# Four graph layers on one core: the softmax weights turned by TensorE from fp32 instead of by DMA from two fp16 halves

## The chip, the cores and the metric

The kernel runs on 1 core of one Trainium2 chip. The metric is the device time of one execution in microseconds (us). The cores' engines are called here TensorE (PE in the profile; PEld is its weight load), VectorE (DVE), ScalarE (ACT), GpSimd (POOL) and SyncE (SP, which only issues DMAs here).

## The reference

128 graphs of 64 nodes with 256 features go through four layers; after each one the input is added and the sum is layer-normalised. The change touches layer 2, attention with 8 heads over the 64 nodes of a graph, in which the scores are multiplied by the adjacency:

```python
scores = jnp.einsum('bhqd,bhkd->bhqk', q, k) * SCALE
mask = (adj_matrix + bond_matrix)[:, None, :, :]
scores = scores * mask
attn = jax.nn.softmax(scores, axis=-1)
ctx = jnp.einsum('bhqk,bhkd->bhqd', attn, v)
ctx = ctx.transpose(0, 2, 1, 3).reshape(b, seq_len, EMBED_DIM)
return jnp.einsum('bse,fe->bsf', ctx, Wo) + bo
```

Layer 0 is a hypergraph convolution with a hidden width of 512, layer 1 a gated softmax over nodes, layer 3 an attention with a gate. Everything is float32 at the kernel's borders.

## The kernel before

**Work units.** Four graphs (256 tokens, two tiles of 128 tokens, `TILES = 2`) are one group; there are 32 groups. A matrix product of two fp32 tensors is done as three fp16 products, hi by hi, hi by lo and lo by hi: ScalarE casts a tensor to its hi part, VectorE (or GpSimd) subtracts that from the fp32 tensor and gives the lo part. The function `mm3` issues the three matmuls, so that lines L497, L498 and L499 stand for most of TensorE's work.

**Pipeline.** The work on a group is cut into six streams, `stream0` to `stream5`, each one step later than the one before: in step s, stream k works on group s - k. Streams 0 and 1 are the convolution, 1 and 2 the layer 1, 2, 3 and 4 the attention, 4 and 5 the gated layer. There are 37 steps: 0 to 5 fill the pipeline (head), 6 to 31 are a loop with all six streams, 32 to 36 drain it (tail). Each stream is a generator that yields between its pieces, and tables written out by hand set in what order an engine takes pieces in a step: `ORDER_PE = [1, 2, 3, 3, 5, ...]` means a piece of stream 1, one of stream 2, two of stream 3, and so on; `HEAD_...` and `TAIL_...` hold the steps of both ends. Each engine works through its list in order, and waits on semaphores. SyncE has an order of its own, in which every step ends with `place_v`, `turn_p` and `store` and the next begins with `place_k`.

**Around the change.** In stream 3, TensorE makes the projections k and v (`bD0`, `bD1`), and the scores of one tile at a time from `qh`, `ql` and `Kbd` (L694). SyncE fills `Kbd` by DMA (`place_k`). VectorE masks the scores (`Sm`, L1221) and takes their maximum (`Smx`, L1226), GpSimd subtracts it (`Ssb`, L1423), ScalarE takes the exponential, `E` (L907), and casts it to `Ehl[:, t, 0]`, and VectorE subtracts to `Ehl[:, t, 1]` (L1232). `turn_p` then turns both halves, eight blocks of 128x128 in one transposing DMA per tile (L404), into `PT`. In stream 4 of the next step TensorE multiplies `PT` by `Vbd` (L710) into the PSUM banks `bF0` and `bF1`, VectorE divides by the row sum into `cx`, TensorE turns `cx` into `bF0` with `turn` (L522: four transposes of 128x128 fp32), ScalarE and VectorE split that (`cFh`, `cFl`), TensorE makes the output projection into `bF1`, and VectorE adds the residual (`preF`, L1255). A layer norm follows (`stF`, `mvF`, `veF`, `rsF`), then GpSimd's product with the gate (`xg`, L1437), a further `turn` (L522), the split into `xgFh` and `xgFl`, and the projection that opens stream 5 (`Wqk`).

Of the kernel before, what the change touches and what calls it, by code (L numbers as in the profile page):

```python
# [24 lines left out]
F16 = mybir.dt.float16  # L25
ALU = mybir.AluOpType
# [30 lines left out]
TAIL_POOL = [[4, 1, 1, 1, 5, 1, 1, 3, 3, 2, 4, 4, 2, 3, 4, 1, 5, 5, 5], [4, 5, 3, 2, 4, 2, 4, 3, 4, 3, 5, 5, 5], [4, 3, 3, 5, 3, 4, 4, 4, 5, 5, 5], [4, 5, 4, 4, 4, 5, 5, 5], [5, 5, 5, 5]]

LAST_LAG = 5
SETUP = LAST_LAG + 1  # L60
STEPS = GROUPS + LAST_LAG
SMALL_INPUTS = 10


def build(nc, x, adj, adj_t, mask, mask_col, w1t, b1, gamma, beta, w2t, b2, wqk1t, wv1, wqt, bq, wkt, bk, wvt, bv,
          wot, bo, wqk3t, bqk, wlt, bl, wrt, wd, bd, out):
    ctx = ExitStack()
    with ctx:
        def sb(name, shape, dt=F32):
# [1418 lines left out]
```

## Time and profile before

| | |
|---|---|
| median of 3 runs | 971.67 us (970.76 to 976.43) |
| time of the profiled execution | 971.67 us |
| span in its profile | 969.7 us |
| busy share of TensorE, VectorE, ScalarE, GpSimd | 93%, 84%, 71%, 70% |
| mean granted TensorE clock | 0.985 |

The span is what the profile shows between the first and the last instruction; 2.0 us of the time lie outside it. The busy time of TensorE counts an instruction from its start to a modelled end, and instructions overlap in it, so the distance between starts says more than the duration does.

### The profile page before, as it was taken

The page shows a single profiled execution, that of the slowest core. Times are in us where ns is not written, and L with a number is a line of the kernel's source. Part 1 is how long each engine was busy: PE and PEld are TensorE (multiplying, and loading weights), DVE is VectorE, ACT ScalarE, POOL GpSimd, SP SyncE. Part 2 cuts the span into 40 slices and gives each one's busy share as a digit, 9 for nine tenths or more (in the row PEclk, how much of TensorE's full clock was granted, in tenths as well). Part 3 has the DMA queues.
Part 4 walks back from the last instruction along what each step waited for, and adds up shares of the span by engine and source line. Part 5 has one row for each costly group of instructions (what it writes and reads, how often), then busy time and mean ns, then how long its engine had stood idle before and what let it go on. Part 6 is the DMA issues. An engine that isn't in the chain of part 4 may idle for free.

```text
span 969.7 us, 32948 instructions
## 1 busy us (share of the span) xinstructions
PE 899.4 (93%) x11484; PEld 776.1 (80%) x11484; DVE 810.9 (84%) x2548; ACT 686.4 (71%) x1484; POOL 676.8 (70%) x1009
## 2 busy tenths in 40 slices
PE   3677899999999999999999999999999999998874
PEld 2566787888888888888888888888888888887642
DVE  5677877888889898888888998888888999888752
ACT  2446657777877777787787777787787777786542
POOL 2667656877777777877777777787777777784441
PEclk9999999999999999999999999999999999999987
DMA  8203332433333333333333333333333333333320
GB/s 228 52 10 72 73 77 55 88 90 86 79 95 88 83 90 76 81 90 84 79 90 93 80 92 77 81 86 84 85 83 95 81 90 89 72 69 65 83 45 22
DMA packets 177676, 78.47 MB, mean 81 GB/s; under 512 B 124642, under 2 KB 173284, under 8 KB 177636
## 3 DMA queue, kind: packets, MB, share of 16 engines
q1 hardware_dynamic: 177636, 77.95, 34.6%
q8 instruction: 23, 0.38, 0.2%
q14 instruction: 17, 0.14, 0.1%
HBM read 35.70 MB, written 8.39 MB: 45 GB/s over the span
## 4 chain that ended last, share of the span: by engine, by line
PE 82%; DVE 8%; ACT 3%; POOL 3%; issue 2%; DMA 1%; SPq 1%; POOLq 0%; ACTq 0%; DVEq 0%
PE bank L497 20%; PE bank L499 19%; PE bank L498 19%; PE bank L522 6%; PE bank L694 4%; PE bank L710 3%; PE bank L772 2%; PE bank L748 1%; PE bank L610 1%; PE bank L654 1%; PE bank L754 1%; PE bank L579 1%; PE bank L761 1%; PE bank L608 1%; PE bank L606 1%
## 5 line engine op out<-in xcount | busy, mean ns | idle before, releaser
L1327 POOL TENSOR_TENSOR rFl<-r,rFh 128x512 f16<-128x512 f32 x64 | 74.2, 1161 | 16.2 <-ACT rFh L783 16.1
L497 PE MATMUL bank<-z1h,W 128*128 128x256 f16 x256 | 71.0, 277 | 3.7 <-DVE z1l L969 3.5
L836 ACT ACTIVATE r<-bank,b1c 128x256 f32<-128x256 f32 x128 | 53.3, 469 | 27.3 <-PE bank L499 27.3
L1334 POOL TENSOR_SCALAR veB<-mvB 128x2 f32<-128x2 f32 x32 | 6.1, 192 | 94.6 <-DVE mvB L1076 94.6
L499 PE MATMUL bank<-z1h,W 128*128 128x256 f16 x256 | 70.6, 276 | 0.0
L498 PE MATMUL bank<-z1l,W 128*128 128x256 f16 x256 | 70.6, 276 | 0.0
L498 PE MATMUL bank<-W,rFh 128*128 128x256 f16 x256 | 70.3, 275 | 0.0
L497 PE MATMUL bank<-W,rFh 128*128 128x256 f16 x256 | 70.3, 275 | 0.0
L499 PE MATMUL bank<-W,rFl 128*128 128x256 f16 x256 | 70.2, 274 | 0.0
L1423 POOL TENSOR_TENSOR late<-late,Smx 128x512 f32<-128x512 f32 x64 | 66.7, 1042 | 2.5 <-DVE Smx L1226 2.4
L1221 DVE TENSOR_TENSOR late<-bank,acD 128x512 f32<-128x512 f32 x64 | 44.2, 690 | 20.4 <-PE bank L694 20.4
L1327 POOL TENSOR_TENSOR y0l<-y,y0h 128x512 f16<-128x512 f32 x32 | 37.6, 1176 | 29.1 <-ACT y0h L783 29.0
L820 ACT ACTIVATE Pf<-bank,Dinv 128x128 f32<-128x128 f32 x64 | 20.0, 363 | 52.3 <-DVE Dinv L1112 52.3
L1232 DVE TENSOR_TENSOR Ehl<-E,Ehl 128x512 f16<-128x512 f32 x64 | 54.1, 846 | 0.9 <-ACT Ehl L783 0.9
L783 ACT ACTIVATE xgFh<-bank 128x512 f16<-128x512 f32 x32 | 19.1, 596 | 48.3 <-PE bank L522 48.2
L807 ACT ACTIVATE x<-preB,nbB,rsB 128x256 f32<-128x256 f32 x64 | 34.9, 593 | 25.0 <-POOL nbB L1344 24.9
L1437 POOL TENSOR_TENSOR late<-g,late 128x512 f32<-128x512 f32 x32 | 48.0, 1501 | 6.1 <-ACT late L805 3.4
L1349 POOL TENSOR_TENSOR gp<-late,bdb 128x512 f32<-128x512 f32 x32 | 40.7, 1271 | 15.7 <-ACT late L920 15.7
L807 ACT ACTIVATE late<-preG,nbG,rsG 128x256 f32<-128x256 f32 x64 | 34.9, 592 | 23.4 <-POOL nbG L1344 23.4
L694 PE MATMUL bank<-Kbd,qh 128*64 128x256 f16 x512 | 46.4, 276 | 2.2 <-DMA Kbd<-kst 2.2
L522 PE MATMUL bank<-ident,late 128*128 128x128 f32 x256 | 40.9, 283 | 4.7 <-POOL late L1437 2.5
L497 PE MATMUL bank<-Wv,x2Fh 128*128 128x128 f16 x256 | 44.5, 219 | 0.0
(284 smaller groups left out, 4289.1 us busy)
## 6 DMA issues: line engine op xcount, KB each, us to landing
Vbd<-vst SPq DMA_DIRECT2D x128, 66.0 KB, 2.1
xin<-x SPq DMA_DIRECT2D x32, 256.0 KB
xres<-x SPq DMA_DIRECT2D x32, 256.0 KB, 2.9
Kbd<-kst SPq DMA_DIRECT2D x128, 64.0 KB, 2.0
out<-late SPq DMA_DIRECT2D x32, 256.0 KB, 2.2
mrow<-mask SPq DMA_DIRECT2D x32, 128.0 KB, 3.2
atA<-adj_t SPq DMA_DIRECT2D x64, 32.0 KB, 2.4
aC<-adj SPq DMA_DIRECT2D x64, 32.0 KB, 2.2
```

The costliest lines, as they stand in the source:

```text
L497: pe.matmul(o, sh, mh, start=start, stop=False, skip_group_check=True)
L498: pe.matmul(o, sh, ml, start=False, stop=False, skip_group_check=True)
L499: return pe.matmul(o, sl, mh, start=False, stop=stop, skip_group_check=True)
L522: m = pe.transpose(o[:, c * TOK + t * P:c * TOK + (t + 1) * P], src[:, t, c * P:(c + 1) * P], ident_[:])
L694: m = pe.matmul(o[64 * b:64 * b + 64, c * 256:(c + 1) * 256], qq[:, c, tok], Kbd[:, :, hl, c, tok], start=(i == 0), stop=(i == 2), skip_gr ...
L807: m = act.activation(dst[:, t], pre[k][:, t], ACT.Identity, bias=nb[k][:, t:t + 1], scale=rs[k][:, t:t + 1])
L836: m = act.activation(r[:, 2 * i + c], (bA, bB)[i][:, c * TOK:(c + 1) * TOK], ACT.Relu, bias=b1c[:, 2 * i + c:2 * i + c + 1], scale=1.0 / WS)
L1221: dve.tensor_tensor(Sm[:, t], (bD0, bD1)[t][:].rearrange("p (h k) -> p h k", h=HEADS), acD[:, at.par, t:t + 1].broadcast_to([P, HEADS, NOD ...
L1232: dve.tensor_tensor(Ehl[:, t, 1], E[:, t], Ehl[:, t, 0], ALU.subtract).then_inc(ev("e_lo"), 1)
L1327: return pool.tensor_tensor(dst, a, b, ALU.subtract)
L1423: pool.tensor_tensor(Ssb[:, t], Sm[:, t], Smx[:, t:t + 1].rearrange("p t h -> p h t").broadcast_to([P, HEADS, NODES]), ALU.subtract).then_ ...
L1437: pool.tensor_tensor(xg[:], g2[:], x3[:, at.par], ALU.mult).then_inc(ev("xg"), 1)
```

## The change

The weights are no longer split and then turned, but turned and then split. `Ehl`, `PT` and the transposing DMAs of `turn_p` go. TensorE gets two new pieces at the end of stream 3, one for each tile: four transposes of 128x128 fp32 from `E` into `bF0` or `bF1`. ScalarE casts the bank to `PTh`, and VectorE subtracts to `PTl` with the helper `low`; both now read PSUM. The transposes wait for `exp`, and the first also for `preF` of the group before, since the banks are those of stream 4. Stream 4's products read `PTh` and `PTl`, and wait for `pt_lo` in place of the DMA's semaphore. All order tables are new. On ScalarE the second exponential and the first cast are now one piece, with the wait for the first transposes between them. The lines of SyncE's issues, of the other functions and of all other arithmetic are as before.

```diff
-ORDER_PE = [1, 2, 3, 3, 5, 2, 4, 4, 2, 0, 1, 5, 0, 2, 0, 5, 3, 4, 0, 0, 1, 3, 5, 4, 5, 2, 1, 5, 2, 0, 0, 1, 4]
+ORDER_PE = [1, 2, 3, 5, 4, 4, 2, 3, 0, 2, 1, 5, 0, 2, 0, 5, 3, 4, 0, 5, 0, 1, 3, 4, 5, 5, 1, 3, 2, 0, 0, 2, 1, 4, 3]
...
-        Ehl = sb("Ehl", [P, TILES, 2, HEADS, NODES], F16)
-        PT = sb("PT", [P, TILES, 2, 4, P], F16)
+        PTh = sb("PTh", [P, TILES, 4, P], F16)
+        PTl = sb("PTl", [P, TILES, 4, P], F16)
...
-            def turn_p(at):
-                for t in range(TILES):
-                    sp.wait_ge(ev("e_lo"), at.tile(t)).then_inc(ev("sp_held"), 1)
-                    if at.earlier(1):
-                        sp.wait_ge(ev("ctx"), at.tile(t, -1)).then_inc(ev("sp_held"), 1)
-                    sp.dma_start_transpose(PT[:, t].rearrange("p l c k -> p (l c) k"),
-                                           Ehl[:, t].rearrange("p l h k -> p (l h k)")).then_inc(ev(f"e_turned{t}"), 16)
-
...
-                at = At(3, j, s)
-                if there(at):
-                    turn_p(at)
...
+                if at.earlier(1):
+                    pe.wait_ge(ev("preF"), at.n(-1))
+                for t in range(TILES):
+                    pe.wait_ge(ev("exp"), at.tile(t))
+                    o = (bF0, bF1)[t]
+                    for hp in range(4):
+                        m = pe.transpose(o[:, hp * P:(hp + 1) * P],
+                                         E[:, t, 2 * hp:2 * hp + 2].rearrange("p h k -> p (h k)"), ident[:])
+                    m.then_inc(ev("e_turned"), 1)
+                    yield
 
             def stream4(at):
                 pe.wait_ge(ev(f"v_bd{at.par}"), at.dma(4))
-                if at.earlier(1):
-                    pe.wait_ge(ev("preF"), at.n(-1))
-                for t in range(TILES):
-                    pe.wait_ge(ev(f"e_turned{t}"), at.chain(16, 16))
+                for t in range(TILES):
+                    pe.wait_ge(ev("pt_lo"), at.tile(t))
...
-                        act.wait_ge(ev("e_lo"), at.tile(t, -1))
+                        act.wait_ge(ev("e_turned"), at.tile(t, -1))
                     act.activation(E[:, t], Ssb[:, t], ACT.Exp, scale=SOFT2).then_inc(ev("exp"), 1)
-                    yield
-                    act.wait_ge(ev("exp"), at.tile(t))
-                    if at.earlier(1):
-                        act.wait_ge(ev(f"e_turned{t}"), at.chain(16, 16, -1))
-                    cast(Ehl[:, t, 0], E[:, t]).then_inc(ev("e_hi"), 1)
+                    if t == 0:
+                        yield
+                for t in range(TILES):
+                    act.wait_ge(ev("e_turned"), at.tile(t))
+                    cast(PTh[:, t].rearrange("p c k -> p (c k)"), (bF0, bF1)[t][:]).then_inc(ev("pt_hi"), 1)
                     yield
...
-                    dve.wait_ge(ev("e_hi"), at.tile(t))
-                    if at.earlier(1):
-                        dve.wait_ge(ev(f"e_turned{t}"), at.chain(16, 16, -1))
-                    dve.tensor_tensor(Ehl[:, t, 1], E[:, t], Ehl[:, t, 0], ALU.subtract).then_inc(ev("e_lo"), 1)
+                    dve.wait_ge(ev("pt_hi"), at.tile(t))
+                    low(PTl[:, t].rearrange("p c k -> p (c k)"), (bF0, bF1)[t][:],
+                        PTh[:, t].rearrange("p c k -> p (c k)")).then_inc(ev("pt_lo"), 1)
                     yield
```

The order of the instructions, at three places. TensorE in a step of the loop, around the end of the piece with `Gm` (stream 1): before, the output products of stream 5 follow.

```order
L499 MATMUL bank<-x1Fh,Gm 128x256
L772 MATMUL bank<-y3h,SAh 64x256 x2
L772 MATMUL bank<-y3l,SAh 64x256 x2
L772 MATMUL bank<-y3h,SAl 64x256 x2
```

TensorE at the same place in the changed kernel, with the first tile's new transposes (L694 of that kernel):

```order
L486 MATMUL bank<-x1Fh,Gm 128x256
L487 MATMUL bank<-x1Fl,Gm 128x256
L488 MATMUL bank<-x1Fh,Gm 128x256
L691 REGISTER_ALU
L694 MATMUL bank<-ident,E 128x128 x4
L654 REGISTER_ALU
L511 MATMUL bank<-ident,x 128x128 x4
L590 REGISTER_ALU
L595 MATMUL bank<-ones,rFh 128x1
```

The first tile's four transposes stand between that piece and the turn of `x2`; the second tile's are the last piece of the step, behind the turn of `xg`. The output products of stream 5 now stand ahead of `Gm`.

SyncE at the end of a loop step, before (-) and in the changed kernel (+):

```order
-L414 DMA Vbd<-vst 64x2x264 x4
-L401 REGISTER_ALU
-L404 DMA_TRANSPOSE PT<-Ehl 128x8x128
-L401 REGISTER_ALU
-L404 DMA_TRANSPOSE PT<-Ehl 128x8x128
-L419 ISA
-L419 DMA out<-late 128x2x256
-L478 REGISTER_ALU
-L478 COMPARE_AND_BRANCH
+L406 DMA Vbd<-vst 64x2x264 x4
+L411 ISA
+L411 DMA out<-late 128x2x256
```

The two transposing DMAs, which stood between the DMAs of `Vbd` and the store, are gone; the next step's `Kbd` DMAs follow the store in both.

VectorE in step 34, in which stream 3 works for the last time, before:

```order
L969 SCALAR_TENSOR_TENSOR y3l<-bank,y3h 128x512
L1221 TENSOR_TENSOR late<-bank,acD 128x512
L1226 TENSOR_REDUCE Smx<-late 128x8
L969 SCALAR_TENSOR_TENSOR cFl<-bank,cFh 128x512
L1278 ISA SA,bank<-bank,atG 128x64
```

VectorE at the same place in the changed kernel:

```order
L966 SCALAR_TENSOR_TENSOR cFl<-bank,cFh 128x512
L966 SCALAR_TENSOR_TENSOR vst<-bank,vst 128x16x32
L1264 SCALAR_TENSOR_TENSOR Ql<-qt,Qh 128x512
L966 SCALAR_TENSOR_TENSOR y3l<-bank,y3h 128x512
L1251 SCALAR_TENSOR_TENSOR preF<-bank,x2b 128x512
L1068 BN_STATS stF<-preF 128x6 x2
```

`cFl` and `preF` now stand ahead of the masked scores of the last group (before L1221, now L1218); before, `preF` came behind both tiles' scores and maxima.

## Rows read from the trace of the kernel before

**Rows 1.** The page: span, and busy time of each engine.
```profile
span 969.7 us, 32948 instructions
PE 899.4 (93%) x11484; PEld 776.1 (80%) x11484; DVE 810.9 (84%) x2548; ACT 686.4 (71%) x1484; POOL 676.8 (70%) x1009
```

**Rows 2.** Three stretches (steps 0-5, 6-30, rest): length, busy PE, PEld, DVE, ACT, POOL, clock, DMA.
```profile
0.00:166.00 166.00, 124.87 (x1357) 103.33 (x1358) 118.42 (x350) 89.42 (x191) 100.76 (x147) 0.97 0.34 81
166.00:844.00 678.00, 677.99 (x8949) 596.10 (x8949) 608.73 (x1953) 528.88 (x1150) 518.24 (x776) 1.00 0.36 85
844.00:970.00 126.00, 96.58 (x1186) 76.63 (x1180) 83.74 (x247) 68.05 (x144) 57.76 (x88) 0.93 0.26 57
```

**Rows 3.** TensorE's timeline: start, duration; first instruction of stream 0 in steps 6 and 31.
```profile
165.97 0.22 PE L568 MATMUL bank<-HBh,HT 128*128 128x128 f16 x1
...
844.25 0.22 PE L568 MATMUL bank<-HBh,HT 128*128 128x128 f16 x1
```

**Rows 4.** TensorE's timeline in the loop: a turn, its neighbour, and a lone transpose.
```profile
504.85 0.60 PE L522 MATMUL bank<-ident,x 128*128 128x128 f32 x4
505.29 0.27 PE L497 MATMUL bank<-x1Fh,Gm 128*128 128x256 f16 x1
505.39 0.27 PE L498 MATMUL bank<-x1Fl,Gm 128*128 128x256 f16 x1
...
528.97 0.33 PE L754 MATMUL bank<-ident,SAs 128*128 128x128 f32 x1
529.13 0.27 PE L497 MATMUL bank<-Wo,cFh 128*128 128x256 f16 x1
```

**Rows 5.** Groups of instructions, TensorE: busy and mean ns of one, idle before it.
```profile
L522 PE MATMUL bank<-ident,x 128*128 128x128 f32 x256 | 38.9, 274 | 3.7 <-ACT x L805 2.3 <-ACT x L807 1.1 <-DVE late L1221 0.2
```

**Rows 6.** Groups of instructions, VectorE and ScalarE: both splits, from SBUF and from PSUM.
```profile
L1232 DVE TENSOR_TENSOR Ehl<-E,Ehl 128x512 f16<-128x512 f32 x64 | 54.1, 846 | 0.9 <-ACT Ehl L783 0.9
...
L969 DVE SCALAR_TENSOR_TENSOR x1Fl<-bank,x1Fh 128x512 f16<-128x512 f32 x32 | 21.8, 682 | 4.6 <-ACT x1Fh L783 4.5
```
```profile
L783 ACT ACTIVATE Ehl<-E 128x512 f16<-128x512 f32 x64 | 40.3, 630 | 3.9
...
L783 ACT ACTIVATE x1Fh<-bank 128x512 f16<-128x512 f32 x32 | 19.0, 593 | 1.4 <-PE bank L522 1.4
```

**Rows 7.** Waits of TensorE behind 844 us: what waited, us in total, times, longest.
```profile
PE bank L754 <- POOL SAs L1442: 3.9, 3, 1.6
...
PE bank L710 <- DMA PT<-Ehl: 0.5, 1, 0.5
```

**Rows 8.** GpSimd's timeline in the loop: the lo part of y0, and the last sum ahead of L606.
```profile
517.52 1.16 POOL L1327 TENSOR_TENSOR y0l<-y,y0h 128x512 f16<-128x512 f32 x1 [0.88 <-ACT y0h L783]
...
533.69 0.73 POOL L1380 TENSOR_TENSOR rsq<-rsq 128x256 f32<-128x256 f32 x1
```

**Rows 9.** TensorE's timeline in the loop: the instructions that those two release.
```profile
519.13 0.27 PE L497 MATMUL bank<-y0h,Ph 128*128 128x256 f16 x1
...
535.91 0.17 PE L606 MATMUL bank<-ones,rFh 128*128 128x1 f16 x1
```

**Rows 10.** The chain that ended last, steps 34 and 35, in order of time.
```profile
923.35 0.60 DVE preF L1255
...
925.13 0.65 DVE Ehl L1232
...
925.94 1.28 SPq L404
...
927.41 3.17 DMA PT<-Ehl
...
930.63 0.88 PE bank L710 x23
```

**Rows 11.** TensorE's timeline in the tail: the turn of xg and the projection behind it.
```profile
928.95 0.66 PE L522 MATMUL bank<-ident,late 128*128 128x128 f32 x4 [1.50 <-POOL late L1437]
...
931.44 0.40 PE L497 MATMUL bank<-xgFh,Wqk 128*128 128x256 f16 x1
```

More of the change, by code:

```diff
@@ L57 @@
-TAIL_POOL = [[4, 1, 1, 1, 5, 1, 1, 3, 3, 2, 4, 4, 2, 3, 4, 1, 5, 5, 5], [4, 5, 3, 2, 4, 2, 4, 3, 4, 3, 5, 5, 5], [4, 3, 3, 5, 3, 4, 4, 4, 5, 5, 5], [4, 5, 4, 4, 4, 5, 5, 5], [5, 5, 5, 5]]
+ORDER_PE = [1, 2, 3, 5, 4, 4, 2, 3, 0, 2, 1, 5, 0, 2, 0, 5, 3, 4, 0, 5, 0, 1, 3, 4, 5, 5, 1, 3, 2, 0, 0, 2, 1, 4, 3]
+ORDER_ACT = [3, 5, 1, 2, 5, 4, 0, 3, 0, 0, 5, 0, 1, 4, 5, 0, 0, 0, 0, 0, 0, 1, 4, 3, 2, 4, 2, 4, 1, 3, 2, 3, 4, 5]
+ORDER_DVE = [2, 0, 2, 0, 4, 0, 1, 0, 0, 0, 4, 3, 4, 0, 5, 0, 0, 2, 1, 2, 1, 4, 4, 1, 0, 5, 3, 5, 0, 5, 5, 3, 2, 3, 2, 5, 2, 4, 3, 4, 1, 4, 3, 4, 5, 0, 2, 0, 0, 1, 5, 5, 1, 2, 1, 3, 3, 4]
@@ new lines @@
+ORDER_POOL = [1, 0, 0, 0, 1, 0, 1, 1, 1, 3, 5, 4, 1, 3, 0, 2, 0, 2, 0, 0, 4, 4, 3, 0, 4, 5, 0, 5, 5]
+HEAD_PE = [[0, 0, 0, 6, 0, 0, 6, 6, 0, 0], [1, 0, 0, 0, 1, 0, 0, 1, 1, 0, 1, 0], [2, 1, 2, 2, 0, 2, 0, 1, 0, 0, 0, 1, 2, 1, 6, 2, 1, 0, 0], [2, 1, 3, 2, 3, 2, 1, 0, 2, 0, 3, 0, 0, 0, 3, 1, 1, 3, 2, 1, 0, 2, 3, 0], [2, 3, 1, 3, 4, 4, 0, 2, 0, 2, 1, 4, 2, 3, 0, 3, 4, 0, 0, 2, 1, 1, 3, 2, 1, 0, 3, 4, 0], [3, 2, 4, 4, 1, 5, 2, 0, 2, 3, 5, 0, 4, 1, 0, 2, 0, 0, 4, 5, 3, 1, 3, 1, 5, 2, 5, 5, 3, 1, 0, 2, 4, 3, 0]]
@@ new lines @@
+HEAD_POOL = [[0, 0, 0, 0, 6, 0, 0, 0, 0, 0, 0], [0, 0, 0, 6, 1, 0, 1, 6, 1, 1, 1, 1, 0, 0, 0, 0, 6, 0, 0], [0, 0, 0, 6, 1, 1, 0, 6, 2, 2, 1, 1, 1, 6, 1, 6, 0, 0, 0, 0, 6, 0, 0], [0, 0, 1, 1, 0, 0, 1, 1, 3, 1, 2, 1, 3, 2, 0, 0, 0, 0, 3, 0, 0], [0, 0, 1, 0, 0, 1, 1, 3, 1, 1, 2, 2, 4, 4, 3, 4, 3, 0, 0, 0, 0, 4, 1, 0, 0], [1, 0, 0, 0, 0, 1, 4, 1, 1, 1, 3, 1, 0, 2, 2, 3, 5, 4, 0, 0, 4, 0, 3, 4, 5, 5, 0, 5, 0]]
+TAIL_PE = [[1, 3, 4, 4, 2, 5, 3, 2, 4, 1, 2, 5, 4, 3, 2, 5, 3, 1, 5, 5, 1, 2, 3, 5, 1, 2, 4, 3], [3, 5, 2, 4, 4, 5, 2, 4, 2, 3, 4, 5, 3, 2, 5, 3, 5, 5, 2, 3, 4, 2, 3], [3, 5, 4, 4, 3, 4, 5, 4, 5, 3, 3, 5, 5, 5, 3, 3, 4], [4, 4, 5, 4, 5, 4, 5, 5, 5, 5, 4], [5, 5, 5, 5, 5, 5]]
@@ new lines @@
+TAIL_ACT = [[4, 3, 1, 5, 2, 3, 4, 5, 5, 4, 1, 1, 5, 3, 2, 4, 1, 2, 4, 3, 4, 3, 2, 5], [5, 4, 3, 5, 2, 4, 5, 4, 3, 4, 5, 4, 2, 3, 2, 4, 3, 2, 3, 5], [4, 3, 5, 4, 3, 5, 5, 4, 5, 4, 3, 4, 3, 3, 4, 5], [4, 5, 4, 5, 4, 5, 4, 5, 4, 4, 5], [5, 5, 5, 5, 5]]
+TAIL_DVE = [[4, 4, 4, 2, 4, 2, 1, 4, 3, 4, 1, 1, 5, 5, 2, 1, 2, 3, 3, 3, 2, 5, 5, 5, 2, 2, 5, 4, 1, 4, 4, 3, 3, 1, 2, 5, 5, 5, 3, 1, 4, 1, 3, 2], [4, 4, 2, 4, 4, 4, 2, 3, 2, 5, 4, 5, 3, 4, 2, 5, 4, 5, 3, 4, 5, 3, 2, 5, 2, 2, 3, 3, 5, 5, 2, 5, 4, 3, 2, 3], [4, 4, 4, 4, 4, 3, 4, 3, 5, 5, 4, 4, 5, 5, 4, 5, 3, 3, 5, 3, 3, 5, 5, 5, 3, 3, 4], [4, 4, 4, 4, 4, 4, 5, 5, 4, 5, 5, 5, 4, 4, 5, 5, 5, 5, 4], [5, 5, 5, 5, 5, 5, 5, 5, 5]]
@@ L59 @@
+TAIL_POOL = [[1, 3, 4, 1, 1, 1, 1, 5, 3, 1, 2, 2, 4, 4, 3, 4, 5, 5, 5], [3, 4, 5, 3, 4, 4, 2, 2, 4, 3, 5, 5, 5], [3, 4, 5, 4, 3, 4, 3, 4, 5, 5, 5], [4, 5, 4, 4, 4, 5, 5, 5], [5, 5, 5, 5]]
 LAST_LAG = 5
@@ L704, in stream4 @@
                 for t in range(TILES):
-                    pe.wait_ge(ev(f"e_turned{t}"), at.chain(16, 16))
+                    pe.wait_ge(ev("exp"), at.tile(t))
                     o = (bF0, bF1)[t]
                     for hp in range(4):
-                        for i, (pt, hl) in enumerate(((0, 0), (0, 1), (1, 0))):
+                        m = pe.transpose(o[:, hp * P:(hp + 1) * P],
+                                         E[:, t, 2 * hp:2 * hp + 2].rearrange("p h k -> p (h k)"), ident[:])
+                    m.then_inc(ev("e_turned"), 1)
+                    yield
+            def stream4(at):
+                pe.wait_ge(ev(f"v_bd{at.par}"), at.dma(4))
+                for t in range(TILES):
+                    pe.wait_ge(ev("pt_lo"), at.tile(t))
+                    o = (bF0, bF1)[t]
+                    for hp in range(4):
+                        for i, (pt, hl) in enumerate(((PTh, 0), (PTh, 1), (PTl, 0))):
                             for b in range(2):
                                 m = pe.matmul(o[64 * b:64 * b + 64, hp * 66:(hp + 1) * 66],
-                                              PT[:, t, pt, hp, 64 * b:64 * b + 64], Vbd[:, at.par, b, hl, :, 4 * t + hp],
+                                              pt[:, t, hp, 64 * b:64 * b + 64], Vbd[:, at.par, b, hl, :, 4 * t + hp],
                                               start=(i == 0), stop=(i == 2), skip_group_check=True)
```

14 lines of the change are left out of this document (2 added, 12 removed).

## The prediction

> **What bounds the kernel now.** I read the busy times first, then the same by stretch, then TensorE's timeline. TensorE is busy 93% of the span, VectorE 84% [rows 1]. An average over head, loop and tail doesn't say what binds in each. By stretch it does [rows 2]: from 166 to 844 us TensorE is busy 677.99 of 678.00 us; ahead of that it idles 166.00 - 124.87 = 41.1 us, behind it 126.00 - 96.58 = 29.4 us. In the loop VectorE, the next one, has 608.73 of 678.00 us, or 90%.
>
> A busy TensorE isn't yet a full one, since modelled ends overlap. So look at starts. Steps 6 and 31 begin stream 0 at 165.97 and 844.25 us [rows 3]; 678.28 / 25 = 27.13 us per step. Inside a step, matmuls with 256 fp16 columns start 0.10 to 0.11 us apart although each is shown with 0.27 us [rows 4], which is 256 columns at the full clock of 2.4 GHz. The granted clock is 1.00 in the loop [rows 2]. The loop thus runs at TensorE's column rate, with no wait in it: each column more makes it longer, and nothing that another engine or a DMA gives back makes it shorter.
>
> **The change, part by part.**
>
> *Added on TensorE.* Two pieces of four fp32 transposes per group. The four of a turn start at 504.85, and the next piece at 505.29 [rows 4]: 0.44 us. That is the price, and not the 0.60 us of the row, nor four times the mean of 274 ns [rows 5], which hold the latency of the array that the next instruction overlaps. The new ones have the same form (128x128 fp32, identity as the other operand). Their neighbours are full-array instructions (`Gm`, the turn of `x2`, the turn of `xg`, `W`). A lone transpose behind the 64-wide score products costs 0.16 us from start to start [rows 4], which bounds what a worse neighbour could add: 0.05 us per piece. So 0.88 us per group, 0.98 at most. The products with `Vbd` keep their count and shapes. The loop has 26 steps, each with one group in stream 3: 26 x 0.88 = **22.9 us**. No cover exists there.
>
> *Head, groups 0 to 2.* 3 x 0.88 = 2.6 us are added to steps 3 to 5, where TensorE idles part of the time; over steps 0 to 5 its busy share is 75% [rows 2]. The bounds are 0 (all hidden) and 2.6. New order tables can move either end by a few us more. I take **+1.8**, nearer to the upper bound, since the waits there hang on VectorE and GpSimd chains that the pieces don't shorten.
>
> *Tail, groups 29 to 31.* Another 2.6 us, of which step 34's 0.88 lie in idle time: +1.8. Against that, here the DMA is on the chain [rows 10]: the lo part starts at 925.13 and ends at 925.78; SyncE issues at 925.94 for 1.28 us, the DMA lands 3.17 us later, and TensorE goes on at 930.63, which is 4.85 us from the end of the lo part. With the cast (0.63) and the subtraction (0.65) the old way takes 6.1 us from the exponential. The new way: 0.60 for the turn [rows 4], 0.59 for the cast and 0.68 for the subtraction from PSUM [rows 6], some 0.15 for three hand-overs: 2.0 us. It saves 4.1 us of latency. What is late next? The turn of `xg` starts at 928.95 after a wait of 1.50 us for GpSimd, and behind it 0.66, a cast of 0.59 and a subtraction of 0.68 end at 930.9; the projection started at 931.44 [rows 6, 11]. Left as it is, that chain would let only 0.5 us through. But `preF`, at 923.35 [rows 10], opens that chain, and the new VectorE order puts it ahead of the masked scores. So between 0.5 and 4.1 us; I take 3.0. The tail comes to 1.8 - 3.0 = **-1.2 us**.
>
> *Removed DMAs.* In the loop they cost nothing: even in the tail TensorE waited only 0.5 us for `PT` directly [rows 7]. Taking two issues out of SyncE's row lets the store and the next `Kbd` go earlier, which no waiting instruction in the loop needs.
>
> *ScalarE and VectorE.* Per tile the cast goes from 630 to 593 ns, the subtraction from 846 to 682 [rows 6]: VectorE gets 2 x 0.16 = 0.33 us per step back, ScalarE 0.07. Worth nothing while TensorE binds; it keeps cover. If TensorE were not full, 26 x 0.33 = 8.5 us would be the most.
>
> *New waits.* The first transposes wait for `exp` and `preF`. In the new order of TensorE the first tile's scores are eleven pieces ahead of its transposes, and the output projection, which `preF` needs, is four pieces ahead (o2, o1 and `Gm`, over 3 us at 0.11 per matmul, against 0.68 for `preF`). What stands behind the transposes, in turn, is all of TensorE's row. The second tile's transposes end the step; then come cast and subtraction (1.3 us), then ScalarE's and VectorE's split of `xg`, queued behind them (0.6 and 0.7, partly beside each other), and the projection of `xg` three pieces (2.7 us) into the next step. That fits with some 0.4 us to spare. Cover of that size is what the loop has already: the lo part of y0 ends at 518.68 and is used at 519.13; the last sum ends at 534.42, its user starts at 535.91 [rows 8, 9]. I take 0 for waits, with 0.3 us per step as the bound.
>
> **Sum.** 22.9 + 1.8 - 1.2 = 23.5 us on the profiled execution's own time of 971.67 us (span 969.7 and 2.0 around it), which is also the median: **995.2 us**, 2.4% slower.
>
> **The Trainium skill beside the rows.** Four transposes take 0.44 us from start to start in the loop, 0.11 each [rows 4], while one row's mean is 274 ns [rows 5]. The Trainium skill, TensorE: Matmul & The Clock Gate, Part 4: PE-mode transpose, gives about 275 ns for a 128x128 transpose inside a kernel. The trace agrees with it as a duration. Taken as occupancy it is the last rival below; what it would give is an estimate of 256 x 0.275 = 70 us. The Trainium skill, VectorE: DVE Perf Modes, Rules for kernel authors, says to use TensorE for a 128x128 transpose if PSUM will do as its destination, and the DMA crossbar otherwise. By that rule this change should pay; the trace supports it for latency, 2.0 against 6.1 us in the tail, and speaks against it where TensorE is the full engine. It is rival B's mechanism.
>
> **Rivals.**
>
> *A, new waits in the loop.* The table fits too tightly and one hand-over comes late each step: 0.3 x 26 = 7.8 us more, **1003 us**. For it: covers below 0.5 us [rows 8, 9]. Against it: the loop before has covers as small and waits nowhere, and VectorE has more room than before.
>
> *B, the ends give it back (the other side).* The three hand-overs of the tail and the three of the head each lose up to 4.1 us of latency, and the new tables close gaps behind them. Nothing hidden, the change costs 32 x 0.88 = 28.2 us, or 999.8 us. From 18.4 us saved at the ends on, the result is within 1% of before; all of the tail's 29.4 us would make it 999.8 - 29.4 = **970.4 us**; over 1% faster takes 37.9 us, so 8.5 of the head's idle 41.1 besides. For it: that idle time exists [rows 2]. Against it: the largest waits of the tail are for other things, as for GpSimd's `SAs` with 3.9 us [rows 7], and the last three steps are chains of their own.
>
> *C, better ends only.* A small part of that: tail and head win some 10 us more than I take, **985 us**.
>
> *D, a transpose holds TensorE for its 274 ns* [rows 5]: 256 x 0.274 = 70 us, **1042 us**. Against it: rows 4, in the same form.
>
> **How the numbers follow.** Forecast (990 to 999): 0.77. A (999 to 1004): 0.13. C (981 to 990): 0.05. B: 0.04, of it 0.01 faster by over 1%. D: 0.01. A difference under 1% (9.7 us) is what a measurement of this kernel can't well tell from none. The range takes in the forecast's, A, and half of C: 986 to 1003 us. Faster 0.01, same 0.03, slower 0.96.
>
> **What would show it.** The step of the loop goes from 27.13 to about 28.0 us, TensorE still without a wait in it and at clock 1.00; the new transposes start 0.11 us apart; the row of 4 shows a duration near 0.60. VectorE's subtractions take 0.68. In the tail the products with `Vbd` follow the exponential within 2 to 2.5 us. I am wrong if the loop's step stays near 27.1 (then TensorE had room that starts don't show), if waits appear at the projections of `xg` or y0 (A), or if the tail behind step 31 gets shorter by over 8 us (B, C).

## The result, and the profile after

The changed kernel takes **999.06 us** (median of 4 runs, 996.97 to 1000.54) beside 973.86 us for the kernel before (4 runs, 970.76 to 976.43) on the same chip: a ratio of 1.0259, interval 1.0217 to 1.0301. It is slower, as forecast (995.2, range 986 to 1003); the median lies at the upper end of the forecast's own band (990 to 999), where rival A's begins. Its profiled execution took 999.22 us, 27.55 more than that of before.

The page of the changed kernel, first the span and the busy times:

```profile
span 997.4 us, 33103 instructions
PE 932.1 (93%) x11740; PEld 802.4 (80%) x11740; DVE 790.2 (79%) x2548; ACT 687.2 (69%) x1484; POOL 674.4 (68%) x1009
```

The same three stretches as in [rows 2], then the first instruction of stream 0 in steps 6 and 31, as in [rows 3]:

```profile
0.00:168.50 168.50, 127.61 (x1379) 106.11 (x1380) 114.29 (x352) 89.16 (x192) 99.63 (x147) 0.96 0.28 71
168.50:873.00 704.50, 703.99 (x9152) 616.70 (x9150) 593.05 (x1951) 530.55 (x1151) 518.05 (x776) 1.00 0.24 63
873.00:997.00 124.00, 100.51 (x1217) 79.58 (x1213) 82.84 (x248) 67.50 (x144) 56.69 (x88) 0.90 0.17 41
```
```profile
168.49 0.22 PE L557 MATMUL bank<-HBh,HT 128*128 128x128 f16 x1
...
873.06 0.22 PE L557 MATMUL bank<-HBh,HT 128*128 128x128 f16 x1
```

The busy share of TensorE is 93% in both pages, so the share alone shows nothing of what was lost. The starts do. Step 6 begins 168.49 - 165.97 = 2.5 us later; steps 6 to 30 take 704.57 instead of 678.28 us, 26.3 more, or 28.18 per step instead of 27.13; from step 31 to the end of the span it is 124.3 instead of 125.4 us, 1.1 less. The sum is 27.7 on the span. VectorE works 20.7 us less than before [rows 1]; run 3 below shows that this bought nothing in the loop.

TensorE's timeline in the loop, the two new pieces and what follows each:

```profile
522.46 0.60 PE L694 MATMUL bank<-ident,E 128*128 128x128 f32 x4
522.89 0.60 PE L511 MATMUL bank<-ident,x 128*128 128x128 f32 x4
...
527.91 0.60 PE L694 MATMUL bank<-ident,E 128*128 128x128 f32 x4
528.35 0.27 PE L486 MATMUL bank<-W,rFh 128*128 128x256 f16 x1
```

They take 0.43 and 0.44 us from start to start and are shown with 0.60, like the turn of [rows 4]. That makes 0.87 of the 1.06 us by which a step from 7 to 30 is longer (28.18 against 27.12). The rest is in no list of waits: from 168.5 to 873 us the view of waits names none for TensorE, since here a late start of 0.2 us hides under the modelled end of the instruction before it. It shows when the starts of each piece of a step are laid side by side in both traces. The turn of `cx` and the projection behind it, TensorE, before and after:

```profile
524.54 0.66 PE L522 MATMUL bank<-ident,late 128*128 128x128 f32 x4
525.03 0.28 PE L497 MATMUL bank<-z1h,W 128*128 128x256 f16 x1
```
```profile
512.70 0.66 PE L511 MATMUL bank<-ident,late 128*128 128x128 f32 x4
513.37 0.28 PE L486 MATMUL bank<-z1h,W 128*128 128x256 f16 x1
```

0.49 us before, 0.67 after. The projection needs `z1l`. VectorE's timeline, before and after:

```profile
524.29 0.68 DVE L969 SCALAR_TENSOR_TENSOR z1l<-bank,z1h 128x512 f16<-128x512 f32 x1
```
```profile
512.26 0.22 DVE L1274 CUSTOM_DVE_ANT_0 SA<-bank,atG 128x64 f32<-128x64 f32 x1 [0.35 <-PE bank L745]
...
512.59 0.72 DVE L966 SCALAR_TENSOR_TENSOR z1l<-bank,z1h 128x512 f16<-128x512 f32 x1
```

Before, `z1l` ended at 524.97, 0.06 us ahead of its user. In the new VectorE order it stands behind `SA`, which waits 0.35 us for the products of `Qh` and `Ql`, and it ends at 513.31, 0.06 ahead of a user that by then is 0.18 late. So 0.06 us is what the hand-over itself takes: in this case's traces, an operand from VectorE or GpSimd that TensorE visibly waits for (`z1l`, `Pl` and, in the runs below, `cFl`, `y3l` and `y0l`) ends 0.05 to 0.06 us ahead of its user. The 0.06 before was therefore no cover at all (cover is the time by which an operand could be later without delaying its user), and `Pl`, which ended 0.09 ahead of the product with `x`, had 0.03.

That product is the second place. The product before it, `v1` (`x1F` by `Wv`), grew from 1.31 to 1.33 and 1.37 in alternate steps, since `Pl` now ends 0.06 ahead of the start behind it; with 0.01 in the product with `x` that makes 0.05 a step. A lone transpose (`SAs`) costs 0.06 less on the mean of 21 steps (0.11 from start to start, against 0.17; one is in rows 4). It now stands between full-array products; in runs 7 and 8 below, which keep the DMA transposes, it takes 0.11 too where a full-array turn stands directly ahead of it (0.17 in run 9, where it starts after a wait), so this is its place and not the missing DMA. 0.87 + 0.18 + 0.05 - 0.06 = 1.04.

In the tail, the last group's way from the exponential to the products with `Vbd` (steps 34 and 35, the group of rows 10), ScalarE's and TensorE's timelines in the changed kernel, and the same before:

```profile
954.73 0.63 ACT L904 ACTIVATE E<-late 128x512 f32<-128x512 f32 x1
```
```profile
955.41 0.66 PE L694 MATMUL bank<-ident,E 128*128 128x128 f32 x4 [0.20 <-ACT E L904]
...
957.34 0.26 PE L707 MATMUL bank<-Vbd,PTh 128*64 128x66 f16 x4 [0.65 <-DVE PTl L966]
```
```profile
924.95 0.62 ACT L907 ACTIVATE E<-late 128x512 f32<-128x512 f32 x1
```
```profile
929.53 0.57 PE L710 MATMUL bank<-Vbd,PT 128*64 128x66 f16 x24
```

From the end of the second exponential to the first product it is 957.34 - 955.36 = 2.0 us, where it was 929.53 - 925.57 = 4.0. But measured from the start of step 31 the exponential itself comes 1.0 us later (81.67 against 80.70), so the products come 1.0 earlier (84.28 against 85.28). The chain that ended last no longer passes through this group's transposes; between 954 and 961 us it goes through the layer norm of stream 5. Up to these products and behind them, before and changed (columns as in [rows 2]):

```profile
844.25:929.53 85.28, 74.28 (x964) 61.42 (x963) 70.27 (x206) 55.66 (x118) 49.14 (x69) 1.00 0.35 73
929.53:969.70 40.17, 22.05 (x217) 14.97 (x216) 13.22 (x41) 12.26 (x25) 8.37 (x18) 0.77 0.08 24
```
```profile
873.06:957.34 84.28, 78.28 (x999) 64.78 (x997) 69.25 (x207) 55.88 (x120) 48.69 (x72) 1.00 0.21 50
957.34:997.40 40.06, 22.18 (x216) 14.74 (x216) 13.53 (x42) 11.55 (x24) 7.94 (x17) 0.68 0.07 22
```

### The profile page after: what moved, and what is told of

Read it like the earlier page. It is cut to its first block, busy times and chain, and to the rows that moved or that the text cites. A ratio compares the mean times of both kernels' runs of the same rounds, so it can differ in the third digit from the quotient of the medians.

```text
span 997.4 us, 33103 instructions
## 1 busy us (share of the span) xinstructions
PE 932.1 (93%) x11740; PEld 802.4 (80%) x11740; DVE 790.2 (79%) x2548; ACT 687.2 (69%) x1484; POOL 674.4 (68%) x1009
## 4 chain that ended last, share of the span: by engine, by line
PE 86%; DVE 5%; ACT 3%; issue 2%; POOL 2%; DMA 0%; SPq 0%; ACTq 0%; POOLq 0%; DVEq 0%
PE bank L486 21%; PE bank L488 20%; PE bank L487 20%; PE bank L511 5%; PE bank L683 4%; PE bank L694 3%; PE bank L707 3%; PE bank L769 2%; PE bank L745 1%; PE bank L599 1%; PE bank L568 1%; PE bank L758 1%; PE bank L643 1%; PE bank L597 1%; PE bank L595 1%
## 5 line engine op out<-in xcount | busy, mean ns | idle before, releaser
L1323 POOL TENSOR_TENSOR xl<-xin,xh 128x512 f16<-128x512 f32 x32 | 40.0, 1251 | 19.1 <-ACT xh L780 19.1
L1218 DVE TENSOR_TENSOR late<-bank,acD 128x512 f32<-128x512 f32 x64 | 44.0, 688 | 10.8 <-PE bank L683 10.7
L780 ACT ACTIVATE PTh<-bank 128x512 f16<-128x512 f32 x64 | 37.8, 590 | 18.8 <-PE bank L694 18.7
L1120 DVE TENSOR_SCALAR rmean<-bank 128x2 f32<-128x2 f32 x32 | 5.1, 160 | 52.8 <-PE bank L599 52.8
L780 ACT ACTIVATE z1h<-bank 128x512 f16<-128x512 f32 x32 | 19.1, 597 | 39.9 <-PE bank L488 39.9
L486 PE MATMUL bank<-Wv,x2Fh 128*128 128x128 f16 x256 | 44.8, 220 | 0.0
L487 PE MATMUL bank<-Wv,x2Fh 128*128 128x128 f16 x256 | 44.5, 219 | 0.0
L488 PE MATMUL bank<-Wv,x2Fl 128*128 128x128 f16 x256 | 44.5, 219 | 0.0
```

What stands on the lines that cost most here:

```text
L486: pe.matmul(o, sh, mh, start=start, stop=False, skip_group_check=True)
L487: pe.matmul(o, sh, ml, start=False, stop=False, skip_group_check=True)
L488: return pe.matmul(o, sl, mh, start=False, stop=stop, skip_group_check=True)
L780: return act.activation(dst, src, ACT.Copy, scale=scale)
L1218: dve.tensor_tensor(Sm[:, t], (bD0, bD1)[t][:].rearrange("p (h k) -> p h k", h=HEADS), acD[:, at.par, t:t + 1].broadcast_to([P, HEADS, NOD ...
L1323: return pool.tensor_tensor(dst, a, b, ALU.subtract)
```

## The experiments

The kernel before, run beside them, took 971.0 to 972.4 us (medians of 7 runs each; the single ones lie between 966 and 980). A difference of a few microseconds in one run's time says little; the mean step of the loop, which repeats within 0.01 us in runs with the same loop, says more.

**1. `z1l` ahead of `SA`.** The changed kernel with one move in VectorE's loop order. In VectorE's instructions, each step:

```order
 L966 SCALAR_TENSOR_TENSOR vst<-bank,vst 128x16x32
+L966 SCALAR_TENSOR_TENSOR z1l<-bank,z1h 128x512
 L1271 REGISTER_ALU
 L1274 ISA SA,bank<-bank,atG 128x64
```

> The changed kernel with one swap in VectorE's order of the loop: the lo part of z1 (z1l) stands ahead of the row sums of stream 5 (SA), behind which it stood. Theory (the loop's step is 28.18 us, 0.18 more than the eight transposes explain, because z1l waits in VectorE's row behind SA, which waits for TensorE's s3, and TensorE's next projection waits for z1l): the turn of cx takes 0.49 us from its start to the projection's, as before the change, in place of 0.67, and the step falls to 28.00 us, 26 x 0.18 = 4.7 us off the time. Rival (the transposes into PSUM make TensorE itself slower at that place, whatever VectorE does): 0.67 stays, the step stays 28.18, the time the same.

Measured: 999.05 us (one run), step 28.20 us. TensorE's timeline there, the turn of `cx` and its follower, then the scores' second piece and the output projection:

```profile
512.87 0.66 PE L511 MATMUL bank<-ident,late 128*128 128x128 f32 x4
513.37 0.27 PE L486 MATMUL bank<-z1h,W 128*128 128x256 f16 x1
...
516.63 0.41 PE L683 MATMUL bank<-Kbd,qh 128*64 128x256 f16 x4
...
517.63 0.28 PE L486 MATMUL bank<-Wo,cFh 128*128 128x256 f16 x1 [0.16 <-DVE cFl L966]
```

The turn is back at 0.50 us, so the place was right. The step did not get shorter, against the forecast of 28.00: the scores' piece grew from about 0.78 to 1.00, because `cFl` on VectorE now ends later (it runs from 516.90 to 517.57, behind `stC`, `SAl` and `mvC`). The wait moved.

**2. `Pl` ahead of `cx` (second tile) as well.**

```order
 L1238 RECIPROCAL rinv<-bank 128x8
+L966 SCALAR_TENSOR_TENSOR Pl<-bank,Ph 128x256
 L1242 TENSOR_TENSOR late<-bank,rinv 128x256
 L1071 REGISTER_ALU
 L1073 BN_AGGR mvB<-stB 128x2 x2
-L966 SCALAR_TENSOR_TENSOR Pl<-bank,Ph 128x256
```

> As e1_z1l_first, and the lo part of P (Pl) also stands ahead of the second half of cx in VectorE's order of the loop. Theory: the projection ahead of z1, which takes 1.38 us from start to start in the changed kernel and 1.31 before, loses 0.07 us of hidden wait, and the step comes to 27.93 us: 26 x 0.25 = 6.5 us off the changed kernel, which leaves it 1.8 to 2.0% above the kernel before. Rival (this was not a wait, or cx becomes the late one): 28.00 or more.

Measured: 994.83 us (4 runs, 994.22 to 1002.75), ratio to before 1.0249 [1.0165, 1.0332], step 28.145, where 27.93 was expected and the rival said 28.00 or more. `v1` is at 1.31; the product with `x` grew by 0.07 (now `y3l` ends 0.06 ahead of the start behind it) and the wait for `cFl` remains at 0.11 to 0.14.

**3. `cFl` ahead of `SAl` and `mvC`, `cx` behind `y3l`.**

```order
 L1068 BN_STATS stC<-preC 128x6 x2
-L966 SCALAR_TENSOR_TENSOR SAl<-bank,SAh 128x128
-L1073 BN_AGGR mvC<-stC 128x2 x2
 L1246 REGISTER_ALU
 L966 SCALAR_TENSOR_TENSOR cFl<-bank,cFh 128x512
+L966 SCALAR_TENSOR_TENSOR SAl<-bank,SAh 128x128
+L1073 BN_AGGR mvC<-stC 128x2 x2
```

> The changed kernel with three moves in VectorE's loop order beside the one of z1l: Pl ahead of cx (second tile), as in the run before; cx (second tile) behind y3l; cFl directly behind stC, so that the Wo projection need not wait for SAl and mvC. Theory (the waits at TensorE's hand-overs are set by the place of these few pieces, and TensorE's own row is 27.95 us): the scores' second piece falls from 0.89 and 0.92 to about 0.75, the projection P,x from 0.84 to 0.77, the step from 28.145 to 27.93 to 27.98 us, the time to about 26 x 0.19 = 5 us below that run, 990 us. Rival (VectorE has no spare time in that stretch, so each piece moved ahead makes another late by as much): the step stays at 28.10 to 28.15 and one more piece of TensorE's row grows by 0.1 to 0.2. In both the kernel stays slower than before by at least 17 us, since the eight transposes cost 0.87 us a step and nothing hides them.

Measured: step **27.933** us (27.93 or 27.94 in each of the 24 steps from 7 to 30), as forecast. The rival, VectorE without spare time, is refuted. Each piece of TensorE's row is back at the length that it had before, within 0.01 us, but for those that have other neighbours. TensorE's own row is thus 27.93 us, 0.81 above the 27.12 before, and 0.81 is what the transposes cost (0.87 - 0.06). The time, though, was 997.5 us (4 runs, 994.93 to 997.82), ratio 1.0249 [1.0171, 1.0326]: 5 us below run 2 were expected and none was seen. In the profiled execution step 6 began at 175.27 us, 6.8 later than in the changed kernel with the same head. Steps 6 to 30 took 698.3 us instead of 704.6. What the loop gave, the head of that execution took; that does not tell what the other three executions did.

**4. The changed kernel once more.**

> The changed kernel once more, unchanged, beside the others: how much of the differences in the head (start of step 6) and in the tail is the run's own. If the orders set them, step 6 begins at 168.5 within 1 us, the step is 28.18 within 0.02 and the rest from step 31 on 124 within 2 us; if the granted clock of each run sets them, they lie apart by more, up to the 7 us by which the run with four moved pieces began its step 6 later with the same head.

Measured: 998.58 us; step 6 at 167.77, step 28.18, from step 31 to the end 124.5 us. So the orders set all three within 1 us here, and the head of run 3 is an exception. Almost all of that arose in step 1, which took 27.6 us instead of 21.4. Between 40 and 60 us its granted clock was 0.61, where the changed kernel had 0.91:

```profile
40.00:60.00 20.00, 15.92 (x100) 11.90 (x101) 7.91 (x25) 6.38 (x13) 10.14 (x17) 0.61 0.08 20
```

Why it fell there was not settled.

**5. The turns of `cx` and `xg` twice, in the kernel before.** The DMA transposes stay; eight fp32 transposes more per group, whose output is the same.

```
-                turn(bF0, cx).then_inc(ev("cx_turned"), 1)
+                turn(bF0, cx)
+                turn(bF0, cx).then_inc(ev("cx_turned"), 1)
...
-                turn(bG, xg).then_inc(ev("xg_turned"), 1)
+                turn(bG, xg)
+                turn(bG, xg).then_inc(ev("xg_turned"), 1)
```

> The kernel before, with the DMA transposes kept, in which the turns of cx and of xg are each done twice into the same bank: eight further fp32 transposes of 128x128 per group, the same count as the change adds, and nothing else. Theory (what the change costs is TensorE's time alone, 0.11 us per transpose): the step goes from 27.12 to 28.00 us or, since here the second turn stands in the chains that lead to the next projections, up to 28.1; 26 x 0.88 = 22.9 us in the loop and 5 us at the ends, 998 to 1001 us. Rival 1 (a transpose holds TensorE for its 274 ns): the step becomes 29.3 us. Rival 2 (the change costs through the removed DMAs' new neighbours or through PSUM, not through TensorE's count): the step stays below 27.5 us.

Measured: 1009.14 us (one run), step 28.325. TensorE's timeline, the doubled turn and its follower:

```profile
515.67 1.09 PE L522 MATMUL bank<-ident,late 128*128 128x128 f32 x8
516.60 0.27 PE L497 MATMUL bank<-z1h,W 128*128 128x256 f16 x1
```

0.93 us for eight (0.88 at `xg`, from 501.98 to 502.86), where there were 0.49 and 0.44: 0.88 us a step, the 0.11 each of the forecast. Rival D, 274 ns each, would have made the step 29.3. But the step grew by 1.20, more than the 28.1 us expected at most; head and tail took 4.1 and 3.9 us more. TensorE and GpSimd at the product with `y0`:

```profile
509.91 0.16 PE L574 MATMUL bank<-wcl,HT 128*128 128x1 f16 x1
510.17 0.28 PE L497 MATMUL bank<-y0h,Ph 128*128 128x256 f16 x1
```
```profile
508.81 1.31 POOL L1329 TENSOR_TENSOR y0l<-y,y0h 128x512 f16<-128x512 f32 x1 [1.76 <-ACT y0h L785]
```

`y0l` ends at 510.12 and releases the product at 510.17; the 0.45 us of [rows 8, 9] are down to the 0.05 of the hand-over, and 0.25 us of wait stands in their place (0.07 more at `v1`, where `Pl` is late). 0.88 + 0.25 + 0.07 = 1.20. My reading, which no further run tests: lengthening TensorE's row at one place moves its pieces against those of the other engines, and the tight hand-overs pay.

**6. The order of step 34 alone, in the kernel before,** with its DMA transposes.

```
-TAIL_PE = [..., [3, 5, 3, 4, 5, 4, 3, 4, 3, 5, 4, 5, 5, 5, 4], ...]
+TAIL_PE = [..., [3, 5, 3, 4, 4, 4, 5, 4, 5, 3, 3, 5, 5, 5, 4], ...]
```

(the tables of the other three engines for that step likewise)

> The kernel before, with the DMA transposes kept, and only step 34 in the changed kernel's order: on TensorE the output projection ahead of the masked scores' products, on VectorE preF ahead of the masked scores, ScalarE and GpSimd to match. Theory (the tail gets shorter only if the DMA's latency and the order both go): the products with the turned weights of the last group still start within 1 us of 930.6 us, and the projection behind them with them, so that the end moves by less than 1.5 us; loop and head stay. Rival (the order alone gave the tail its time back): the span gets 2.5 to 4 us shorter.

Measured: 978.13 us (one run, inside the range of the runs of before), step 27.12; from step 31 to the end 133.1 us instead of 125.4, so that the expectation (within 1.5 us) and its rival (shorter) both missed. Its last stretch, and its waits behind 844 us:

```profile
843.00:976.00 133.00, 100.83 (x1186) 79.22 (x1180) 84.31 (x247) 68.02 (x144) 58.01 (x88) 0.85 0.25 54
```
```profile
PE bank L710 <- DMA PT<-Ehl: 5.5, 3, 4.2
```

The order without the short way costs: TensorE waits 4.2 us at once for the landing, 0.5 in all before [rows 7]. Of the 7.7 us, 5.6 lie ahead of the last group's products with `Vbd` (90.84 us from the start of step 31 instead of 85.28, at a granted clock of 0.96 against 1.00), and 2.1 behind them (42.30 instead of 40.17, at 0.62 against 0.77). Part of it is that the second exponential itself comes later here, 85.0 us from the start of step 31 against 80.7 before and 81.7 in the changed kernel. So this order alone did not give the tail its gain; the run leaves open how it would do with the exponential in its place, and it does not touch the other new tables of head and tail.

**7. The opposite edit: `cx` by DMA.** If 0.11 us per transpose is the price, the kernel before should gain by turning `cx` on the DMA as well.

```
-                turn(bF0, cx).then_inc(ev("cx_turned"), 1)
...
+                for t in range(TILES):
+                    sp.dma_start_transpose(cF[:, :, :, t * P:(t + 1) * P].rearrange("p l c k -> p (l c) k"),
+                                           cxhl[:, t].rearrange("p l d -> p (l d)")).then_inc(ev(f"c_turned{t}"), 16)
```

> The kernel before with the opposite edit: cx too is cast and split in SBUF and turned by two DMA transposes from SyncE, and its four TensorE transposes (0.49 us a step with their hand-over) are gone; orders of the four engines are adjusted by hand. Theory (TensorE's own row sets the step, whatever turns the matrix): the step falls from 27.12 to 26.63 if nothing is late, and to no less; with one new wait of the size seen so far (0.1 to 0.3 us) it is 26.7 to 26.95; 26 groups give 5 to 12 us back, and the latency of one more DMA transpose (about 6 us from cast to landing against about 2) in each of the last five steps takes 2 to 5 us, so 961 to 969 us. Rival (the other rows are as tight, the saving comes back as waits): step 27.1 or more, time 971 to 976. In the trace the pieces before and behind the Wo projection tell which: it waits for the DMA transposes if their way from cx to landing is longer than the 6 us between them.

Measured: 1069.07 us (4 runs), ratio 1.0991 [1.0909, 1.1073]; step 28.75 (28.56 without step 30, which took 33.0), and head and tail 21 and 37 us longer, where the turn by DMA lies open. TensorE's waits in steps 6 to 30 (what waited, us in total, times, longest):

```profile
PE bank L512 <- DVE Pl L990: 30.0, 25, 1.4
PE bank L774 <- DVE SAl L990: 13.8, 24, 0.6
PE bank L512 <- DMA cF<-cxhl: 3.4, 1, 3.4
```

The first two, which recur each step, are not the DMA: up to step 29 the landing came in time. Only in step 30 did TensorE wait for it, 3.4 us at once. What I had moved to make `cx` early had made `Pl` late, and the relus ahead of `SAh` had made `SAl` late.

**8. The same in the loop alone, those two places mended.**

> As the run before (cx turned by DMA instead of TensorE), but in the 26 groups of the loop alone: the first two and the last four groups turn cx on TensorE as the kernel before, so no head or tail step waits for a landing. The loop's orders are mended where the trace of that run showed TensorE waiting: Pl for P,x now ahead of y3l and preB's followers on VectorE (1.4 us a step there), SAh directly behind the relus on ScalarE (0.7 us a step). Theory (TensorE's own row is the bound, and its waits hang on the place of few pieces): the step falls from 28.75 to 26.65 to 26.9 us, 0.2 to 0.5 us under the kernel before; head and tail return to its 166 and 125 us within the clock's 3 us; time 959 to 967 us beside 971 for the kernel before. Rival (the DMA turn's longer way, or VectorE's and ScalarE's rows, make a step of 27.1 or more whatever the order): 971 us or more, and one piece of TensorE's row shows 0.3 us or more of waiting that no order given here removes.

Measured: 1072.28 us (4 runs), ratio 1.1001 [1.0953, 1.1049], step 30.73. Head and tail came back within 8 and 7 us of before. In the loop:

```profile
PE bank L508 <- DVE pcol L1208: 65.4, 25, 2.7
PE bank L533 <- ACT x L817: 15.6, 25, 0.6
```

`pcol`, a 0.16 us instruction now behind `y3l`, held `v1` for 2.6 us a step. In every second step it cost more than that. Two windows of one such step, ahead of the wait and behind it, and then the one behind the wait in the step before (length, busy times by engine, granted clock, DMA):

```profile
541.30:543.50 2.20, 2.20 (x27) 2.01 (x28) 1.96 (x8) 1.33 (x4) 1.01 (x1) 1.00 0.25 60
546.50:549.10 2.60, 2.56 (x13) 1.81 (x14) 0.90 (x4) 0.00 (x0) 1.05 (x3) 0.50 0.41 87
```
```profile
516.50:519.10 2.60, 2.54 (x50) 2.30 (x52) 0.91 (x5) 0.34 (x1) 1.04 (x3) 1.00 0.45 79
```

TensorE stood idle for 2.62 us and then ran 2.6 us at a granted clock of 0.50, 1.2 GHz; the twelve matmuls of `v1` took 2.54 instead of 1.31 us. One step earlier it had stood idle for 2.61 us and went on at 1.00, with 1.32 us for `v1`. From step 8 on the two alternate, and the steps are 31.46 and 29.98 us long. Why it was every second one was not settled.

**9. `pcol`, `y3l`, `x2` and `x2Fh` moved once more.**

> As the run before (cx turned by DMA in the loop's 26 groups), with the places of four pieces mended: wrec and pcol directly behind Dinv on VectorE, since the product v1 waited 2.6 us a step for pcol and then ran 3 us at a granted clock of 0.50; y3l ahead of preB; on ScalarE x2n ahead of the first rsq, since its turn waited 0.6 us, and x2Fh ahead of tanh. Theory (the orders alone made that run slow, and TensorE's row without cx's turn is 26.63 us): the step falls from 30.73 to 26.65 to 26.95 us; with head and tail as in that run, time 959 to 968 us, below the kernel before. Rival (VectorE has 3.9 us of pieces between Dinv and y3l in which TensorE has 3.9 us of products, so that no order fits and something is late each step by 0.3 us or more): 27.0 us or more and 970 us or more.

Measured: 1031.24 us (4 runs), ratio 1.0574 [1.0512, 1.0637], step 29.20. Its waits in steps 6 to 30:

```profile
PE bank L766 <- POOL SAs L1469: 22.4, 25, 0.9
PE bank L533 <- POOL late L1464: 9.0, 25, 0.4
PE bank L508 <- DVE z1l L991: 7.6, 25, 0.3
PE bank L508 <- DVE Pl L991: 5.2, 25, 0.2
```

The large waits are gone and four smaller ones stand there, two of them behind GpSimd, whose row waits for `mvB`. The rival holds for the orders I gave: something was late each step. Whether some order of all four engines reaches 26.63 us stays open; none of these three does, and no run here beats the kernel before.

## Why the prediction was right, and what it missed

The direction, the size and the reason held; one step, the waits in the loop, did not, and 999.06 us stands where the forecast's own band ends and rival A's begins. On the span, 27.7 us were measured and 23.5 forecast: the loop from step 6 to 30 took 4.3 us more than its 22.0, the head 0.7 more, and the rest from step 31 on 0.8 less. By its steps, on the profiled executions:

- *TensorE is full in the loop, so columns added there are time.* Right: 0.87 us a step forecast as 0.88; run 5 confirms the price in the other kernel, run 3 the row without waits.
- *Waits in the loop: 0.* **This step failed.** There were 0.18 + 0.05 us a step, about 6 us of time, and 1.5 of them came back by the lone transpose below; that leaves the loop's 4.3 us, about the 4 by which 995.2 was short of the profiled 999.2. I weighed the two hand-overs with 0.45 and 1.5 us [rows 8, 9] and did not look for the tightest, `z1l`, whose 0.06 us were no cover, and `Pl` with 0.03; and I read the projection of `xg` as the risk, where nothing was late (its lo part ends 0.21 us ahead). Rival A had the mechanism and priced it at 0.3. Its test, a wait in the list at the projections of `xg` or `y0`, would not have found it: the list is empty here, and in run 1 it names only 13 of the 25 waits for `cFl`. Starts show them all.
- *Lone transpose 0.16.* I used it as a bound for the new pieces; they took 0.11. Its own cost fell to 0.11 by its new place, a gain of 0.06 that I had not counted.
- *Head +1.8.* It was 2.5; in three more executions with the same head it was 2.5, 1.7 and 1.8 (runs 1, 2, 4), and run 6, with the head of before, began step 6 0.9 us earlier than before did. Right within that scatter, but for run 3, which has the same head and began step 6 9.3 us later than before, at the lower clock shown there. How much of it is the transposes and how much the new tables no run divides.
- *From step 31 on.* Step 31's 0.88 and the tail's -1.2 made -0.3; it was -1.1, and -4.4 in run 2. Up to the last group's products with `Vbd`, at a clock of 1.00, it was -1.0 (84.28 against 85.28), and the four further runs with these tables (1 to 4) have 84.0 to 84.3. What follows differs with the granted clock: 40.06 us at 0.68 here, 36.86 at 0.85 in run 2, against 40.17 at 0.77 before. At 0.77 the changed kernel's stretch would lie between run 3's 38.36 (at 0.80) and run 1's 39.59 (at 0.72), an estimate, which is 0.6 to 1.8 us less than before. My 6.1 us for the old way had a flaw: the lo part at 925.13 and SyncE's 1.28 us are the first tile's, and the landing at 930.63 is the second's. Tile by tile, from the end of the second exponential to the first products it was 4.0 us and is 2.0. So the latency gained was 2.0 us and not the 4.1 that I had worked out or the 3.0 that I took, and only a part of it reached the end.
- *Removed DMAs worth nothing in the loop.* Right: the DMA share fell from 0.36 to 0.24, and in run 3, where no piece waits, the step is longer by just what the transposes cost.
- *VectorE and ScalarE.* The subtraction is 681 ns against 846, the cast 590 against 630, as taken. (The two subtractions are different instructions, TENSOR_TENSOR and SCALAR_TENSOR_TENSOR, so their difference is not the memory's alone.) The time saved did not keep the cover, as I had supposed it would: that of `z1l`, `Pl` and `cFl` shrank, while `SAl`'s grew, by their new places in the row.
- *Rivals B and C* (the ends give it back) are refuted: the head took 2.5 us more and the rest from step 31 on gave 1.1. *D* is refuted by run 5.

The groups of the two new splits in the changed kernel, VectorE's and ScalarE's:

```profile
L966 DVE SCALAR_TENSOR_TENSOR PTl<-bank,PTh 128x512 f16<-128x512 f32 x64 | 41.3, 681 | 0.4 <-ACT PTh L780 0.3
```
```profile
L780 ACT ACTIVATE PTh<-bank 128x512 f16<-128x512 f32 x64 | 37.8, 590 | 18.8 <-PE bank L694 18.7
```

The rule that rival B rested on, TensorE rather than the crossbar for a 128x128 transpose where PSUM will do as its destination (the Trainium skill, VectorE: DVE Perf Modes, Rules for kernel authors), agrees here with the latency (2.0 us against 4.0 in the tail) and not with the time (999.06 us against 973.86): the way got shorter, the full engine's row got longer. Runs 7 to 9 show the other half: a DMA turn takes no piece of TensorE's row, but in each of these three orders, which made room for its longer way, something else came late.

## What to carry to other kernels

Where one engine starts its instructions back to back, price a move onto it by start-to-start times and expect all of it in the time, whatever the other engines save. Then list every hand-over into that engine by the time between its end and its user's start, the smallest first, and ask which of them the new order touches. Where that time is the hand-over's own (0.06 us here), there is no cover: it turned into 0.2 us a step that no list of waits showed, and moving one piece forward made the piece it passed late. Latency gained by dropping a DMA counts only where the chain is open, here for 1 us or a little more in the tail.

## What the hardware showed that I had not expected

- A single idle stretch of 2.6 us on TensorE, recurring each step, was followed in every second step by a stretch of 2.6 us at a granted clock of 0.50 (run 8), so that there the wait cost about 4 us (2.6 idle, 1.2 in `v1`, 0.3 in the product with `x`), and 2.6 in the steps between. Waits of 1.3 to 1.4 us in run 7 were followed by full speed (the product with `x` took 0.78 us).
- From the end of a lo part on VectorE or GpSimd to the start of the matmul that waited for it are 0.05 to 0.06 us in the loop, for the five operands named above (`z1l`, `Pl`, `cFl`, `y3l`, `y0l`).
- The granted clock of the head and the tail differs between kernels and executions: 0.93, 0.90 and 0.85 for the last stretch of before, after and run 6, and 0.61 in one stretch of the head of run 3. The last 37 to 42 us, behind the last products with `Vbd`, took 36.86 us at a clock of 0.85 (run 2) and 40.06 at 0.68 (the changed kernel) with the same tables. Differences of a few microseconds in the ends can't be read as work.
- The DMA transposes of `cx` (run 8) took 1.25 us each on SyncE and landed 2.5 us after issue, against 3.1 for `PT`, which moves twice as much (medians), and never held TensorE in the loop.
